# Second layers as seven products of halves with partial sums kept in SBUF, rows normalised in the first stage, and bank pairs that finish together

### What is the reference?

```python
def _ln(x, g, b):
    m = x.mean(-1, keepdims=True)
    v = ((x - m) ** 2).mean(-1, keepdims=True)
    return (x - m) / jnp.sqrt(v + 1e-05) * g + b

def enc(W1, b1, g, be, W2, b2):
    h = jax.nn.gelu(_ln(x @ W1.T + b1, g, be), approximate=False)
    return (h @ W2.T + b2).reshape(Bsz, N, D)
sr = enc(er_W1, er_b1, er_g1, er_be1, er_W2, er_b2)
si = enc(ei_W1, ei_b1, ei_g1, ei_be1, ei_W2, ei_b2)
...
h = jnp.concatenate([z, r_x], axis=1)
h = jnp.maximum(h @ W_top1 + b_top1, 0.0)
```

### What does the change do?

- Second layers: each encoder's second matrix product is made as seven Strassen products of halves. GELU output stays in SBUF in float32 and is summed and split for every product, as the weights are; the first product is done in two passes of 4 banks (16 half steps of 12 matmuls) beside the transposes and GELU, the other six in 8 steps of 24. Four SBUF quadrants hold partial sums: the first two products open two quadrants each, bank by bank (one by ScalarE, its negative by VectorE from the same bank), the others are added by VectorE. Finished quadrants are split in four pieces each and stored.
- Rows are normalised on ScalarE in the first stage, before they are stored, half the rows at a time. The order of the first two products is swapped.
- Where a product is added into two quadrants (three of seven in the first layers, the third one in the second), its last two steps are done bank pair by bank pair, and VectorE takes the gather of the finished pairs one step earlier in its order.
- At the start of the third stage 16 of its 32 weight pieces are loaded ahead, where 24 were.

```diff
...
-    X_OF = (((1, 0), (1, 1)), ((0, 0), (0, 1)), ((0, 0),), ((1, 1),), ((0, 1), (1, 1)), ((0, 0), (1, 1)), ((1, 0), (0, 0)))
+    X_OF = (((0, 0), (0, 1)), ((1, 0), (1, 1)), ((0, 0),), ((1, 1),), ((0, 1), (1, 1)), ((0, 0), (1, 1)), ((1, 0), (0, 0)))
     X_SIGN = (1, 1, 0, 0, -1, 1, -1)
-    W_OF = (((0, 0),), ((1, 1),), ((0, 1), (1, 1)), ((1, 0), (0, 0)), ((1, 0), (1, 1)), ((0, 0), (1, 1)), ((0, 0), (0, 1)))
+    W_OF = (((1, 1),), ((0, 0),), ((0, 1), (1, 1)), ((1, 0), (0, 0)), ((1, 0), (1, 1)), ((0, 0), (1, 1)), ((0, 0), (0, 1)))
     W_SIGN = (0, 0, -1, -1, 1, 1, 1)
     FRESH = (True, True, True, True, False, True, False)
 
-    INTO = (((2, True, 1), (3, True, -1)), ((1, True, 1), (0, True, -1)), ((1, False, 1), (3, False, 1)), ((2, False, 1),),
+    INTO = (((1, True, 1), (0, True, -1)), ((2, True, 1), (3, True, -1)), ((1, False, 1), (3, False, 1)), ((2, False, 1),),
             ((0, False, 1),), ((0, False, 1),), ((3, False, 1),))
     FINAL = {2: 1, 3: 2, 5: 0, 6: 3}
+    WHOLE = {5: 0, 6: 1}
...
+    def twice(q):
+        return len(INTO[q % NM]) == 2
...
+            def normalise(br, half, t):
+                act.wait_ge(shift_done, 2 * br + half + 1)
+                i = br * TT + half * TH + t
+                for q in (2 * half, 2 * half + 1):
+                    ins = act.activation(quads[q][:, t, :], quads[q][:, t, :], ACT.Identity, bias=shift[:, i:i + 1],
+                                         scale=g.rstd[:, i:i + 1])
+                ins.then_inc(normed, 1)
+
+            def whole(st):
+
+                for br in range(2):
+                    for m, half in WHOLE.items():
+                        since = st - (br * NM + m + 1) * KH
+                        rows = slice(br * TT + half * TH, br * TT + half * TH + TH)
+                        if since == 7:
+                            act.wait_ge(g.mv_done, rows.stop)
+                            act.activation(g.rstd[:, rows], g.mv[:, rows, 1], ACT.Sqrt, bias=g.eps_ln[:, :]).then_inc(g.std_done, 1)
+                        if 9 <= since < 9 + TH:
+                            normalise(br, half, since - 9)
+
             for st in range(STEPS):
                 br, m, k = parts(st)
                 n = first_piece(st)
...
             for st in range(ALL):
-                add_up(st + 1)
+
+                held = st >= KH + 1 and (st - 1) % KH == 0 and st - 1 <= STEPS and twice((st - 2) // KH)
+                if not held:
+                    add_up(st + 1)
                 low(st)
-                if KH + 1 <= st < STEPS + KH and (st - 1) % KH == 0:
+                if held:
+                    add_up(st + 1)
+                if st >= KH and st % KH == 0 and st <= STEPS and twice(st // KH - 1):
+                    gather((st // KH - 1) // NM, (st // KH - 1) % NM)
+                if st >= KH + 1 and (st - 1) % KH == 0 and st - 1 <= STEPS and not twice((st - 1) // KH - 1):
...
+            def pair(st, t):
+                br, m, k = parts(st)
+                p, r = br * NM + m, st % R
+                if k == 0 and p > 0:
+                    pe.wait_ge(c_made, added(p - 1) + len(INTO[(p - 1) % NM]) * (t + 1))
+                rows = slice(t * P, (t + 1) * P)
+                for c in range(2):
+                    f = slice((1 + c) * W, (2 + c) * W)
+                    ins = split3(pe.matmul, g.ps[:, 2 * t + c, :], hi[:, r, rows], lo[:, r, rows], hi[:, r, f], lo[:, r, f],
+                                 k == 0 and FRESH[m], k == KH - 1, skip_group_check=not FRESH[m])
+                if k == KH - 1:
+                    ins.then_inc(bank_full, 1)
+                elif t == TH - 1:
+                    ins.then_inc(used, 1)
...
     s = Stage(nc, "b")
...
+    ALL = 2 * STEPS
+    READS = 2 * KH + TH * sum(len(i) for i in INTO)
+    FULLS = 2 * KH + TH * (NM - 2)
+    EARLY = 4 * KD
+
+    def parts(st):
+
+        br, i = st // STEPS, st % STEPS
+        return (br, 0, i // KH, i % KH) if i < 2 * KH else (br, i // KH - 1, None, i % KH)
...
+            for st in range(ALL):
+                br, m, p, k = parts(st)
+                if st >= ALL - KH:
+                    next_piece(2 * k)
+                    next_piece(2 * k + 1)
+                for i, (a, b) in enumerate(W_OF[m]):
+                    n = first_piece(st) + i
+                    c = br * 8 + 4 * a + (0 if p is None else 2 * p)
+                    cs = 4 if p is None else 2
+                    kt = k + KH * b
+                    src = g.w_second[c:c + cs, kt // 2].rearrange("c p x -> p c x")[:, :, (kt % 2) * HW:(kt % 2) * HW + HW]
+                    if n >= RW:
+                        freed(n - RW)
+                    sp.dma_start(wraw[:, n % RW, 0:cs * HW].rearrange("p (c x) -> p c x", c=cs), src).then_inc(w_loaded[n % RW], 16)
...
+            def gelu(br, kt):
+                act.wait_ge(turned, br * KI + kt + 1)
+                if br == 1:
+                    act.wait_ge(split, STEPS)
+                    act.wait_ge(g_summed, g_sums(STEPS))
+                bank = 2 * (kt % 2)
+                act.activation(gr[:, place(kt), :], g.ps[:, bank:bank + 2, :].rearrange("p a n -> p (a n)"), ACT.Gelu,
+                               bias=g.cols[:, (2 * br + 1) * KI + kt:(2 * br + 1) * KI + kt + 1],
+                               scale=g.cols[:, 2 * br * KI + kt:2 * br * KI + kt + 1]).then_inc(gelu_done, 1)
+                if kt % 2 == 1 and kt // 2 + 2 < KH:
+                    load_h(br, kt // 2 + 2)
...
+            def open_quad(br, m, f, bank):
+                q = OPENS[m][0]
+                act.wait_ge(bank_full, full(br, m) + f + 1)
+                if br == 1:
+                    act.wait_ge(st_lo[q], 4 * 16)
+                elif q == 2:
+                    for t in range(TT):
+                        act.wait_ge(g.top_stored[t], 16)
+                if q == 1:
+                    act.wait_ge(turned, br * KI + KI)
+                act.activation(cells(q)[:, :, f // N, f % N, :], g.ps[:, bank, :].rearrange("p (c b) -> p c b", b=GB), ACT.Identity,
+                               bias=shift_col(br, q // 2, f)).then_inc(opened, 1)
+
+            def s_high(br, m, i):
+                at = br * 4 * len(FINAL) + 4 * list(FINAL).index(m) + i
+                act.wait_ge(c_made, begun(br, m) + TH * len(INTO[m]))
+                act.wait_ge(st_hi[i % 2], 16 * (at // 2))
+                if at >= 2:
+                    act.wait_ge(s_split, at - 1)
+                act.activation(shi[:, i % 2, :], quarter(FINAL[m], i), ACT.Copy).then_inc(s_hi, 1)
+
+            def next_high(i):
+                act.wait_ge(g_summed, g_sums(last_step(1, 5) + 1))
+                act.wait_ge(g.w_loaded[i % TR], 16 * (i // TR + 1))
+                src = g.wraw[:, i, :] if i < TR else g.xraw[:, :, :].rearrange("p a (b f) -> p (a b) f", b=2)[:, i - TR, :]
+                act.activation(g.hi[:, i, :], src, ACT.Copy).then_inc(g.w_hi, 1)
...
+                        e = last_step(br, m)
+                        if m == 0 and st == e - KH + 3:
+                            for f in range(TH):
+                                open_quad(br, 0, f, TH + f)
+                        if m == 0 and st == e + 3:
+                            for f in range(TH, KH):
+                                open_quad(br, 0, f, f)
+                        if m == 1 and st == e + 3:
+                            for f in range(KH):
+                                open_quad(br, 1, f, f)
+                        at = e + (3 if m == NM - 1 else 4)
+                        if m in FINAL and at <= st < at + 4:
+                            s_high(br, m, st - at)
+
+            for q in range(4):
+                for t in range(TH):
...
+            for st in range(ALL + 8):
+                br, i = st // STEPS, st % STEPS
+                seams(st)
+                if st == last_step(0, 5):
+                    act.wait_ge(st_lo[1], 4 * 16)
                     load_h(1, 0)
                     load_h(1, 1)
-                with pool.Fori(0, KD) as k:
...
+            def add_up(st):
+                if st >= ALL:
+                    return
+                br, m, p, k = parts(st)
+                if st >= 2:
+                    dve.wait_ge(split, st - 1)
+                if len(G_OF[m]) == 2:
+                    a, b = G_OF[m]
+                    dve.wait_ge(gelu_done, (br + 1) * KI)
+                    dve.tensor_tensor(sums[:, st % 2, 0:W], g_block(k, *a), g_block(k, *b),
+                                      ALU.add if G_SIGN[m] > 0 else ALU.subtract).then_inc(g_summed, 1)
+                if len(W_OF[m]) == 2:
+                    n, w = first_piece(st), width(p)
+                    for i in range(2):
...
+            def open_negated(br, m, f, bank):
+                q = OPENS[m][1]
+                dve.wait_ge(opened, br * 2 * KH + KH * m + f + 1)
                 if br == 1:
-                    next_low(16)
-                s_low(br, CH - 1)
+                    dve.wait_ge(st_lo[q], 4 * 16)
```

(185 more changed lines are left out.)

400 lines of the change are left out of this document (158 added, 242 removed).

### What did one profiled run look like?

The page is one execution under the profiler, slowest core; times in us unless marked ns, Lnnn a source line. Parts: engine busy times, 40 slices in busy tenths (PEclk is TensorE's granted clock), DMA queues, the critical chain, the costliest instruction groups (busy, mean ns, idle before and its releaser), DMA issues. The chain is left out here.

```text
span 3022.1 us, 42336 instructions
## 1 busy us (share of the span) xinstructions
PE 2900.8 (96%) x15424; PEld 2507.4 (83%) x15424; DVE 1851.9 (61%) x3035; ACT 1212.7 (40%) x1917; POOL 180.0 (6%) x193
## 2 busy tenths in 40 slices
PE   7999999998999999999899999999999989999898
PEld 6778877887888878888689999999999977787686
DVE  5687668764521135221276676677677659999963
ACT  2222222223411124111255555555555555545553
POOL 1000000000110011110100010010000000000000
PEclk9999999999999999999899999999999999999899
DMA  6566446542532334332513222322322363444410
GB/s 233 187 238 219 140 157 231 201 166 82 167 104 77 104 115 133 104 91 89 174 57 92 76 56 83 84 56 69 97 56 69 98 182 90 105 102 94 144 39 11
DMA packets 397948, 352.99 MB, mean 117 GB/s; under 512 B 280736, under 2 KB 280864, under 8 KB 397600
## 3 DMA queue, kind: packets, MB, share of 16 engines
q1 hardware_dynamic: 375712, 274.09, 30.4%
q0 software_dynamic: 22144, 77.67, 7.5%
HBM read 261.51 MB, written 90.18 MB: 116 GB/s over the span
## 5 line engine op out<-in xcount | busy, mean ns | idle before, releaser
L53 PE MATMUL banks<-a_hi 128*128 128x512 f32 x1024 | 402.3, 393 | 28.1 <-DVE a_lo L325 14.8
L53 PE MATMUL banks<-g_hi,b_whi 128*128 128x512 f32 x1024 | 401.1, 392 | 3.3 <-issue 3.3
L55 PE MATMUL banks<-g_hi,b_wlo 128*128 128x512 f32 x1024 | 399.8, 390 | 0.0
L54 PE MATMUL banks<-a_lo,a_hi 128*128 128x512 f32 x1024 | 399.6, 390 | 0.0
L55 PE MATMUL banks<-a_hi,a_lo 128*128 128x512 f32 x1024 | 399.5, 390 | 0.0
L54 PE MATMUL banks<-g_lo,b_whi 128*128 128x512 f32 x1024 | 399.4, 390 | 0.0
L575 DVE TENSOR_TENSOR b_wlo<-b_wraw,b_whi 128x512 fp32r<-128x512 f32 x128 | 88.2, 691 | 431.4 <-ACT b_whi L515 431.2
L53 PE MATMUL banks<-t_sx,g_hi 128*128 128x256 f32 x1024 | 294.9, 288 | 18.0 <-DMA t_sx<-s_scr 18.0
L54 PE MATMUL banks<-t_sx,g_hi 128*128 128x256 f32 x1024 | 291.5, 285 | 0.0
L55 PE MATMUL banks<-t_sx,g_lo 128*128 128x256 f32 x1024 | 291.5, 285 | 0.0
L1378 DVE TENSOR_SCALAR t_ks<-banks,cols 64x256 f32<-64x256 f32 x512 | 236.4, 482 | 82.8 <-PE banks L55 75.5
(11 more groups left out here) (176 smaller groups left out, 5703.0 us busy)
## 6 DMA issues: line engine op xcount, KB each, us to landing
w_ring<-w_first SPq DMA_DIRECT2D x192, 512.0 KB, 4.2
b_wraw<-w_second SPq DMA_DIRECT2D x128, 256.0 KB, 2.6
t_sx<-s_scr SPq DMA_DIRECT2D x64, 512.0 KB, 4.1
a_scr<-t_at SPq DMA_DIRECT2D x256, 128.0 KB, 1.9
s_axng<-a_scr SPq DMA_DIRECT2D x64, 512.0 KB, 5.1
g_wraw<-w_pieces SPq DMA_DIRECT2D x82, 256.0 KB, 4.3
x_raw<-h_scr POOLq DMA_DIRECT2D x16, 1024.0 KB, 5.8
s_scr<-b_shi POOLq DMA_DIRECT2D x32, 512.0 KB, 4.4
```

The source lines that it names most:

```text
L53: mm(out, ahi, bhi, start=first, stop=False, **more)
L54: mm(out, ahi, blo, start=False, stop=False, **more)
L55: return mm(out, alo, bhi, start=False, stop=last, **more)
```

### How fast was the old version?

| what | before |
|---|---|
| median of 3 runs | 3023.57 us (3019.08 to 3026.49) |
| the profiled execution, its own time | 3025.12 us |
| its span in the trace | 3022.1 us |
| mean granted TensorE clock | 0.984 |
| TensorE (PE) busy | 2900.8 us, 96% of the span |
| VectorE (DVE) busy | 1851.9 us, 61% |
| ScalarE (ACT) busy | 1212.7 us, 40% |
| bytes read and written in HBM | 261.51 MB and 90.18 MB |
| store of 512 KB to `s_scr`, issue to landing, median | 4.4 us |
| load of 1024 KB from `h_scr`, issue to landing, median | 5.8 us |

### Faster or slower?

Change in run time: -2.4%.

| what | before | after |
|---|---|---|
| median | 3024.02 us (3019.08 to 3026.49, 4 runs) | 2950.59 us (2945.66 to 2953.11, 4 runs) |
| ratio | | 0.9757, 95% interval 0.9739 to 0.9775 |
| span of the profiled execution | 3022.1 us | 2948.7 us |
| last matmul of the first stage starts | 734.0 us | 713.1 us |
| last matmul of the second stage starts | 1485.2 us | 1400.6 us |

The kernel became 73.4 us faster. The last three lines of the table cut that into stages: the first is 20.9 us shorter, the second 63.7 us, the idle time ahead of the third is 8.6 us longer, the third 2.7 us longer.

A forecast was written before the change was run, and what follows sets the result against it. The prediction took TensorE to bound both stages and summed 3023.6 - 87 - 12 + 10 + 6 + 8 + 3 = 2952 us, between 2930 and 2988, with a 0.94 chance of faster.

The forecast's parts named there:

- seams of the first layers: First stage: TensorE's waits for gathers, 8.8 and 4.4 us at products added twice, should nearly vanish, -12 us.
- 384 matmuls less: Second layers: the 384 matmuls that go lie wholly on TensorE's path, at 226 ns between matmuls, -87 us.
- openings between the two passes of the first product: Second stage: the second pass waits for openings behind a GELU and high parts, 5 us a time, +10 us in all.
- rest of the half steps: Second layers' first product: half steps run near the length of the loop transpose, GELU, high, low, matmul, +6 us.
- idle time ahead of the third stage: End of second stage: four pieces pass through two buffers, each waiting for a 4.4 us store before loads, +8 us.
- third stage: Third stage: weight pieces come later, +3 us.
- pairs that finish 2.7 us apart: First-stage seams: with two additions a pair, this spacing should make TensorE's waits for gathers nearly vanish, -12 us.
- The way to a slower time: Reread weights can't keep 1 MB per 5.4 us step; 128 steps and half steps wait 0.9 us, 3067 us; slower 0.04.

### Why was the prediction right, and which terms of it were off?

**The main cause.** The kernel went from 3024.0 to 2950.6 us because 384 matmuls of the second layers are gone and TensorE alone paces them. That is 87 us; another 20 came from the seams of the first layers, and some 34 us net were paid in new waits. Before, a chunk of 192 matmuls took 43.52 us; after, a product of 192 takes 43.52 us too, and each encoder has seven products where it had eight chunks: 87.0 us less. With 384 matmuls put back into three of the seven products and nothing else changed, the kernel was 87.3 us slower. The prediction had this term as 87 us, from 884 matmuls in 200 us of a stretch in which TensorE was never idle. The Trainium skill's page "TensorE: Matmul & The Clock Gate", section "Back-to-back issue gap", gives 216 ns for an isolated matmul of 512 columns at the full clock and about 131 ns in a sustained stream; the trace has 226.7 ns in the longest undisturbed streams of this kernel, so it bears out neither, and the measurement decides.

**The rest, term by term**, in us. A seam is where one product ends and the next begins; an opening is the first write of a finished bank into a quadrant, by ScalarE, and its negative by VectorE; a gather is VectorE's addition of finished banks into quadrants; a half step is 12 matmuls of the first product, with transposes and GELU beside it. The measured side is taken from the starts of matmuls in both traces: the time of a stretch less 226.7 ns for each matmul and 104 ns for each transpose in it, compared between the two kernels.

| term | predicted | measured |
|---|---|---|
| 384 matmuls less | -87 | -87.0 |
| seams of the first layers | -12 | -20.0 |
| start of the first stage | 0 | -0.9 |
| openings between the two passes of the first product | +10 | +12.3 |
| rest of the half steps | +6 | +11.5 |
| ScalarE behind a store, encoder two | not seen | +6.0 |
| change from encoder one to two | not seen | -6.2 |
| start of the second stage | 0 | -0.1 |
| idle time ahead of the third stage | +8 | +8.6 |
| third stage | +3 | +2.7 |
| sum | -72 | -73.1 |

The measured terms add up to 73.1 us of the 73.4 between the spans. The largest term and the direction were understood; that the sum of 2952 us came within 2 us was luck, because errors went opposite ways: the seams gave 8 us more than expected, openings and half steps cost 8 us more, and two terms of 6 us that were not seen cancel. Why the half steps cost 11.5 us and not 6 was not tried.

**The step that was most mis-sized: the seams of the first layers.** The prediction took TensorE's idle time at them, 8.8 and 4.4 us, as the whole cost and expected 12 us back. It was 20.0. The two waits count only the time in which nothing was running, while the matmul ahead of a gap is shown as 390 ns long though the next one could start after 227. By the starts, 24 matmuls came 0.84 to 1.01 us after the one ahead, 17.2 us more than at full pace, and short gaps behind them held 2.8 us more. With the pairs and the gather's earlier place taken out, the changed kernel lost 20.8 us again and had 24 such distances again. The Trainium skill's page "Perfetto Trace Analysis", section "Identifying the Most-Contended Engine", says that a Tensor engine's busy share is not a good measure of how close it is to its limit; this trace agrees, with a busy 671.9 us in 700 before and 685.8 after, 13.8 us more, for 93 more matmuls, which are 21.1 us.

**Its mechanism there was half the story.** The prediction gave the gain at the seams to pairs that finish 2.7 us apart. With TensorE back in plain order, but the gather kept where the change had put it in VectorE's order, the kernel lost only 9.2 us. In the first 700 us TensorE did 2927 matmuls with neither, 2974 with the gather's place alone and 3014 with both: 10.7 us at 226.7 ns from the place, 9.1 from the pairs. The place helps because VectorE then stands ready: before, its first gather at the first seam began at 59.39 us, straight behind a low part for a later step; in the run with the gather's place alone it began at 55.22 us, released by the matmul that filled the bank pair.

**The openings** between the two passes of the first product were priced right in kind and a little low, 12.3 us for 10. They cost TensorE a wait of 4.4 us in each encoder, since ScalarE reaches them only behind a GELU and high parts, and the granted clock falls behind the wait: 0.79 in the 16 us around the first, which is a part of the time at 1.2 GHz and the rest at 2.4. One place earlier in the order of ScalarE and VectorE, the wait was 0.8 us, the clock 1.00, and the kernel 9.8 us faster than the changed one, at 2938.4 us. So this was the place of the openings in the order of two engines, not the eviction through two engines.

**What was not seen.** At the start of encoder two the last quadrant of encoder one is split in four pieces through two buffers. ScalarE stands 4.1 us ahead of the fourth piece, and TensorE goes 3.9 us without starting a matmul:

```profile
ACT b_shi L685 <- issue: 4.1, 1, 4.1
```

```profile
L684 ACTq EVENT_SEMAPHORE  x4: 38/38/4880, 1064.2 to 1078.9; - x4
```

The first row, of ScalarE's waits, says "issue"; the second, of line 684 in 1060 to 1090 us, shows what it is. Line 684 is ScalarE's wait for the store that still holds the buffer, here that of the second piece. Three of the four waits took 38 ns, and the last, begun at 1078.9 us, took 4.88 us. That store was issued at 1075.67 us and its last packet landed at 1083.71 us, 8.0 us later, where the median of these stores was 6.0 (and 4.4 before the change). With the pieces spread over more half steps the wait went, but shorter ones took its place, as the DMA engines were full there (share 1.05, 399 GB/s). The Trainium skill's "TensorE: Matmul & The Clock Gate", section "Architectural detail: the array is 16× 32×32, not 1× 128×128", calls the queues of ScalarE and VectorE strictly first in, first out; the trace agrees, with a GELU at 1085.03 us behind that wait, whose transposes were done at 1081.1 us.

On the other side, the change from encoder one to two cost 11.1 us before and 4.8 after. Before, rows whose load was issued at 1117.64 us came 8.5 us late to VectorE, which had to normalise them (line 606), and TensorE waited 4.4 us for that. The waits of 1110 to 1135 us before, then of 1060 to 1068 us after:

```profile
DVE x_raw L606 <- DMA x_raw<-h_scr: 8.5, 1, 8.5
...
PE banks L651 <- DVE x_raw L606: 4.4, 1, 4.4
```

```profile
PE banks L53 <- DVE b_lo L760: 3.0, 1, 3.0
```

After, the rows arrive normalised, two loads are issued well ahead, at 994 us, and half steps begin with what is there. No run separates these three.

**The idle time ahead of the third stage** grew from 14.5 to 23.1 us, as four pieces pass through two buffers. The timeline of ScalarE and VectorE after the last matmul shows it, with the third and fourth pieces released by a store each:

```profile
1402.26 2.00 ACT L685 ACTIVATE b_shi<-c 128x1024 fp32r<-128x1024 f32 x2 [15.05 <-DVE c L780]
...
1406.91 1.06 ACT L685 ACTIVATE b_shi<-c 128x1024 fp32r<-128x1024 f32 x1 [2.65 <-DMA s_scr<-b_shi]
...
1409.80 1.06 ACT L685 ACTIVATE b_shi<-c 128x1024 fp32r<-128x1024 f32 x1 [1.84 <-DMA s_scr<-b_shi]
...
1412.04 4.90 DVE L793 TENSOR_TENSOR g_lo<-x_raw,g_hi 128x512 fp32r<-128x512 f32 x8
...
1418.18 1.91 SPq L1133 DMA_DIRECT2D t_sx<-s_scr  x4
```

VectorE then makes eight low parts of the next weights, 4.9 us, and the load that TensorE needs is issued at 1418.18 us. It could not be issued before all engines had ended the second stage (line 517; SyncE, which issues it, was released at 1417.80 us), and the trace has the two last of them close together: VectorE is done with its low parts at 1416.98 us and GpSimd, which had issued the last store at 1412.71 us, at 1417.63 us; the last store landed at 1416.61 us. So the low parts alone did not hold the load: without them GpSimd's end would still have stood in the way. What the end of the stage would cost with the low parts later and the stores sooner was not tried.

**The way to a slower time**, weights that can't keep the pace of 1 MB in a step of 5.44 us, did not come. Five of the seven products read that much in a step, two read half of it. In 850 to 1050 us the DMA engines moved 233 GB/s at a share of 0.71 and TensorE never stopped. It is not far off. With one product left out, so that row loads in one place and weight pieces of the third stage in another fell together with stores and weights, weights came 6.6 and 11.6 us late to VectorE and the gain was 72.8 us, not 87.

### What carries over to other kernels?

When a change removes matmuls from a stream without gaps, count them and multiply by the distance between their starts; here that term came out to 0.3 us, and seams and new waits decided the rest. Price a seam by the starts of the matmuls around it and not by the idle time shown ahead of them: here 13.2 us idle were 20 us of delay. Then look at what stands ahead of the eviction in the order of the engine that does it: moving a gather or an opening ahead of work that nobody needed yet was worth 10 us in each of two places, without a single operation less.

### What did the runs show of the hardware?

- A wait of TensorE costs more than itself. Around the opening at 757 to 773 us, with waits of 5.1 us in all and a granted clock of 0.79, it lost 7.0 us against full pace (30 matmuls and 21 transposes started), and behind the wait matmuls started 427 ns apart up to 770.2 us. With waits of 1.4 us the clock was 1.00, it lost 1.6 us (48 and 33), and none started 427 ns behind another.
- VectorE's load next to a full TensorE stream cost nothing: at 43 us busy in 200 (kernel before) and at 151 (after) TensorE did 884 matmuls.
- A store of 512 KB took 8.0 us to landing where the DMA engines were full (share 0.97 in 1076 to 1084 us), against a median of 6.0 us for these stores in the whole kernel.
- Loads of 512 KB of weights took 5.0 us to landing in rows of 1 KB (second layers) and 4.3 us in rows of 2 KB (first layers), in stretches with other traffic beside them. Neither figure is shown to come from the rows alone. Weights, rows and stores together filled the DMA engines (share 1.04 to 1.06) at 383 to 399 GB/s.
